# Identity products on TensorE between the stages of an eight-core attention kernel, and part of Wo's product moved

## What was changed

A helper multiplies a bf16 identity by itself, repeated over 512 columns, into a PSUM bank that nobody reads at that time. Calls of it, with a count each, are put into TensorE's program at the places below. TensorE takes its instructions in order, so each of them stands ahead of the products that follow it. The second part makes a function of Wo's product and calls it, in the attentions with `APART` (the two cross attentions), in the last unit after those steps of k > 0 whose plan has only tiles of the first pass left (which are over by then) or nothing; what has not been done then follows behind the unit as before.

```diff
+def keep_busy(nc, const, bank, count):
+
+    for _ in range(count):
+        nc.tensor.matmul(bank, const["identb"][:], const["identb"][:].unsqueeze(1).broadcast_to([P, CH // P, P]), start=True, stop=True)
...
@@ project, TensorE @@
             if not turned:
                 for k in range(KT):
+                    if side and k > 1:
+                        keep_busy(nc, const, ps_y[:, KEPT - 1, :], 2)
                     turn(0, k)
+                if side:
+                    keep_busy(nc, const, ps_y[:, KEPT - 1, :], 2)
+            if early:
+                pe.wait_ge(first_x_loaded[0], 16)
+                keep_busy(nc, const, ps_first[:, 0, :], 7)
...
             if side:
                 side.tensor(pe, fill["end"])
+            if early:
+                pe.wait_ge(tile_done, 11)
+                keep_busy(nc, const, ps_first[:, 0, :], 3)
@@ attention, TensorE @@
+            wo_done = []
+
+            def wo_product(k, r):
+                if not wo_done:
+                    pe.wait_ge(s_done, (UNITS - APART) * NS)
+                    pe.wait_ge(row_done, UNITS)
+                    wait_from(pe, w_done, len(to_split))
+                if k == KT - 1:
+                    pe.wait_ge(last_done, r + 1)
+                elif r == 0:
+                    pe.wait_ge(o_done, k + 1)
...
                     if n in PIECE_BEHIND:
                         ending.tensor(pe, 1)
+                pe.wait_ge(first_done, NS - 2)
+                keep_busy(nc, const, ps_s[:, 1, 0, :], 14)
+            if AHEAD:
+                keep_busy(nc, const, ps_t[:, 0, :], 3)
+            if side:
+                keep_busy(nc, const, ps_od[:].rearrange("p a b -> p (a b)"), 6)
             for i in range(1 if APART else NS + 1):
+                if side and i == NS:
+                    keep_busy(nc, const, ps_od[:].rearrange("p a b -> p (a b)"), 8)
                 use(i)
                 if side and i < NS:
                     side.tensor(pe, fill["tiles"][i])
-            if side:
+            if APART:
+                keep_busy(nc, const, ps_t[:, 0, :], 4)
+            if side:
+                keep_busy(nc, const, ps_od[:].rearrange("p a b -> p (a b)"), 4)
                 pe.wait_ge(side.evicted, side.at["pe"])
...
+                    if APART and (u, k) < (0, LEAD):
+                        keep_busy(nc, const, ps_d[:], 3)
+                    if side and (u, k) < (0, 2):
+                        keep_busy(nc, const, ps_od[:].rearrange("p a b -> p (a b)"), 3)
+                    if APART and u == LAST and k > 0 and all(kind == "use" for kind, _ in plan[u][k]):
+                        wo_product(*divmod(len(wo_done), tiles))
...
-            for k in range(KT):
-                if k < KT - 1:
-                    pe.wait_ge(o_done, k + 1)
-                for r in range(tiles):
...
+            while len(wo_done) < KT * tiles:
+                k, r = divmod(len(wo_done), tiles)
+                if APART and (k, r) == (KT - 1, 0):
+                    keep_busy(nc, const, ps_t[:, 0, :], 5 * tiles - 1)
+                mm = wo_product(k, r)
             mm.then_inc(y_ready, 1)
@@ close_attention, TensorE @@
                 side.tensor(pe, sum(fill))
+                keep_busy(nc, const, side.ps[:, 1, :], 14)
@@ close_and_feed, TensorE @@
+            keep_busy(nc, const, ps_h[:, 0, :], 18 if closing_norm else 2)
             for k in range(KT):
+                if k > 1:
+                    keep_busy(nc, const, ps_h[:, 0, :], 2)
                 wait_from(pe, x_done, k - 1)
...
                 mm.then_inc(x_turned, 1)
+            keep_busy(nc, const, ps_h[:, 0, :], 4)
             pe.wait_ge(x_done, KT)
...
             output(FT - 1)
+            if out is None:
+                keep_busy(nc, const, ps_h[:, 0, :], 8)
```

More of the change, by code:

```diff
@@ L1344, in last_sums @@
                     mm.then_inc(d_done, 1)
+            wo_done = []
[8 more added lines that the diff above has]
+                    pe.wait_ge(o_done, k + 1)
+                rows = slice(r * P, (r + 1) * P)
+                for i, (stationary, moving) in enumerate(((o_hi[:, k, rows], wo_hi[:, k, :]), (o_hi[:, k, rows], wo_lo[:, k, :]),
+                                                          (o_lo[:, k, rows], wo_hi[:, k, :]))):
+                    mm = nc.tensor.matmul(ps_y[:, r, :], stationary, moving, start=(k == 0 and i == 0), stop=(k == KT - 1 and i == 2),
+                                          skip_group_check=True)
+                wo_done.append((k, r))
+                return mm
             if side:
@@ L1378, in _ @@
                 pe.wait_ge(side.lo_done, side.ITEMS.index("wo1") + 1)
-            pe.wait_ge(s_done, (UNITS - APART) * NS)
-            pe.wait_ge(row_done, UNITS)
-            wait_from(pe, w_done, len(to_split))
-            for k in range(KT):
-                if k < KT - 1:
-                    pe.wait_ge(o_done, k + 1)
-                for r in range(tiles):
[L1387 to L1393, removed]
+            while len(wo_done) < KT * tiles:
[3 more added lines that the diff above has]
+                mm = wo_product(k, r)
             mm.then_inc(y_ready, 1)
```

## The computation

```python
# layer 0
q, k, v = x @ Wq + bq, ctx @ Wk + bk, ctx @ Wv + bv
x = x + softmax(q k^T / sqrt(32)) v @ Wo + bo
x = x + gelu(x @ W1 + b1) @ W2 + b2            # 512 -> 2048 -> 512
# layer 1
x = layernorm(x + self_attention(x, mask))      # sa_*
x = layernorm(x + cross_attention(x, ctx))      # ca_*
x = layernorm(x + relu(x @ w1 + b1) @ w2 + b2)
```

## Baseline

| | before |
|---|---|
| runs (us) | 834.37, 834.87, 858.9 |
| profiled execution (us) | 833.69 |
| its span, slowest core (us) | 832.0 |
| spans of the 8 cores (us) | 820.0 to 832.0 |
| TensorE busy | 739.3 us, 89% |
| TensorE weight loads | 512.8 us, 62% |
| VectorE, ScalarE, GpSimd busy | 53%, 46%, 50% |
| mean granted TensorE clock, slowest core | 0.944 |
| DMA | 99.77 MB, mean 120 GB/s |

### Its profile

One profiled execution on the slowest core, in us unless ns is written; L12 is line 12 of the kernel. 1 busy time (PEld: TensorE's weight loads), 2 busy tenths in 40 slices (PEclk: granted clock), 3 DMA queues, 4 the chain that ended last, 5 costly groups with the idle time before them and its releaser, 6 DMA issues. The chain is left out here.

```text
span 832.0 us, 11580 instructions; the slowest of 8 cores (820.0 to 832.0 us)
## 1 busy us (share of the span) xinstructions
PE 739.3 (89%) x4419; PEld 512.8 (62%) x4419; DVE 441.0 (53%) x652; ACT 382.2 (46%) x714; POOL 417.6 (50%) x236
## 2 busy tenths in 40 slices
PE   4999999689999999987999798779797999995994
PEld 3888887554444444335999686546675666553883
DVE  2345442477877888615343223444577676316553
ACT  4422322025666666664643331345333666663651
POOL 4311001156889778892445284554433667782440
PEclk9999999879999999998999999699896999998898
DMA  6998778940333321302651355750899082002520
GB/s 179 275 283 168 192 181 113 252 120 5 87 91 91 91 72 23 98 2 68 198 166 37 126 191 89 168 149 1 190 215 197 11 189 102 1 2 89 165 89 30
DMA packets 56172, 99.77 MB, mean 120 GB/s; under 512 B 6054, under 2 KB 31526, under 8 KB 53030
## 3 DMA queue, kind: packets, MB, share of 16 engines
q1 hardware_dynamic: 56108, 98.95, 47.2%
HBM read 76.45 MB, written 22.28 MB: 119 GB/s over the span
## 5 line engine op out<-in xcount | busy, mean ns | idle before, releaser
L1189 POOL TENSOR_TENSOR attn_pair<-attn_prob 128x768 f32<-128x768 f32 (+1 forms) x98 | 198.4, 2032 | 85.6 <-ACT attn_prob L1414 66.1
L1414 ACT ACTIVATE attn_prob<-attn_ps_t 128x384 f32<-128x384 f32 (+1 forms) x384 | 181.2, 524 | 110.9 <-PE attn_ps_t L1267 107.0
L1500 DVE TENSOR_REDUCE attn_mx<-sums 128x1 f32<-128x1024 f32 x132 | 157.9, 1216 | 57.2 <-PE sums L1218 56.5
L1267 PE MATMUL attn_ps_t<-attn_early_q_st,attn_early_k_st 99*128 99x384 f32 (+1 forms) x512 | 138.7, 363 | 10.4 <-ACT attn_prob L1414 7.2
L1267 PEld LDWEIGHTS attn_ps_t<-attn_early_q_st,attn_early_k_st 99*128 99x128 f32 x512 | 82.0, 195 | 105.6 <-ACT attn_prob L1414 86.6
L1218 PE MATMUL sums<-attn_early_k_st,attn_early_q_st 96*128 96x512 f32 x264 | 88.3, 429 | 0.7 <-DVE attn_mx L1500 0.7
L1982 POOL TENSOR_TENSOR ff_w_lo<-feed_attn,ff_w_hi 128x1024 fp32r<-128x1024 f32 x16 | 41.0, 2563 | 46.3 <-ACT ff_w_hi L1922 46.3
L1962 DVE TENSOR_TENSOR ff_h_lo<-ff_h,ff_h_hi 128x384 fp32r<-128x384 f32 (+1 forms) x32 | 31.9, 998 | 57.9 <-ACT ff_h L1936 57.9
L741 ACT ACTIVATE ctx_t_hi<-ctx_ps_y,columns 128x512 fp32r<-128x512 f32 (+1 forms) x36 | 24.3, 677 | 81.6 <-PE ctx_ps_y L686 68.7
L277 POOL MEMSET attn_early_k_st<- 3x4096 f32 (+1 forms) x4 | 17.5, 4364 | 86.1 <-DVE ctx_t_lo L780 80.3
L780 DVE SCALAR_TENSOR_TENSOR ctx_t_lo<-ctx_ps_y,columns,ctx_t_hi 128x512 fp32r<-128x512 f32 (+1 forms) x36 | 26.2, 735 | 63.9 <-ACT ctx_t_hi L741 63.9
(11 more groups left out here) (261 smaller groups left out, 1474.7 us busy)
## 6 DMA issues: line engine op xcount, KB each, us to landing
attn_early_k_st<-k_hi SPq DMA_DIRECT2D x64, 256.0 KB, 8.1
k_hi<-ctx_t_hi SPq DMA_DIRECT2D x32, 256.0 KB, 6.2
k_lo<-ctx_t_lo SPq DMA_DIRECT2D x32, 256.0 KB, 7.6
attn_early_k_st<-k_lo SPq DMA_DIRECT2D x32, 256.0 KB, 7.8
feed_attn<-in_L_xattn_W SPq DMA_DIRECT2D x16, 512.0 KB, 6.0
feed_attn<-in_L_xattn_w SPq DMA_DIRECT2D x16, 512.0 KB, 3.9
piece_stage<-in_ctx SPq DMA_DIRECT2D x8, 512.0 KB, 4.4
ctx_x<-in_ctx SPq DMA_DIRECT2D x3, 1024.0 KB, 10.1
```

The costliest lines, as they stand in the source:

```text
L1189: nc.gpsimd.tensor_tensor(pair[:, pair_slot(n), :], prob[:, slot_of(u, 2 * p), :], prob[:, slot_of(u, 2 * p + 1), :], ALU.add).then_inc(pa ...
L1267: mm = nc.tensor.matmul(to, k_slot(slot)[0:ROWS, g, k * P:(k + 1) * P], q_st[0:ROWS, slot, g * queries:(g + 1) * queries], start=True, sto ...
L1414: nc.scalar.activation(prob[:, slot_of(u, k), j * BANK:(j + 1) * BANK], ps_t[:, j, 0:BANK], ACT.Exp, scale=SCALE).then_inc(exp_done, 1)
L1500: nc.vector.reduce_max(mx[:, u % 2, n:n + 1], tile, AX.X).then_inc(s_done, 1)
```

## A guess before measuring

TensorE was taken to bound the kernel, idling at stage seams and then running at half clock. From 834.9 us, 20 for the clock and 1 for Wo's part came off, 1 for identities was added: 815 us, between 804 and 828.

## Timing with the edit

The kernel now needs 0.81% less time.

| | before | after |
|---|---|---|
| median of 8 runs (us) | 835.73 | 829.9 |
| ratio of after to before, 95% interval | | 0.9919 [0.9899, 0.9940] |
| profiled execution (us) | 833.69 | 829.96 |
| its spans over the 8 cores (us) | 820.0 to 832.0 | 814.2 to 828.0 |
| granted clock of the 8 cores | 0.941 to 0.948 | 0.972 to 0.985 |

What follows compares the result with a forecast made beforehand.

Steps and rivals of the forecast that it cites:

- The clock would be restored: Behind the stage seams, where the granted clock was 0.50 to 0.67, identity products would hold the clock across the seams.
- The missing clock: Busy stretches behind the seams: busy time times missing clock share is what it costs; 27 us bound, 20 us taken.
- five windows: Windows of 10 us behind the seams, priced at 4.7, 3.0, 3.6, 4.9 and 2.9 us, together 19.1 us.
- the edges: Edges of the half-clock stretches and three shorter dips: some 8 us more by the same reckoning, an estimate.
- The identities would fall into idle time: Identity products put at the seams would fall into TensorE's idle time and cost 1 us or less in all.
- Wo's part: Wo's products moved into the last unit: most absorbed, but the last division behind it stands bare; net gain 1 us.
- the forecast's idle slots: Last unit: TensorE idle about 1.4 us in 10, some 4 us over the unit, absorbing most of the moved work.
- The way in which it would end within 2%: Second cross attention's first unit may wait for keys and VectorE, seams with most waits lose clock: 824 us; within 2% 0.33.

## Looking back

### Why the prediction was wrong

The prediction was 815 us, 804 to 828; measured were 829.9 us, 0.8% below the kernel before and just outside that range.

**The clock would be restored: right.** The time at 1.2 GHz fell from 82 to 26 us per core, and the mean granted clock rose from 0.94 to 0.98. The Trainium skill, in "TensorE: Matmul & The Clock Gate", Part 1, says that the throttled state is the default, that activity releases it, and that the ratio of its activity monitor was measured at two values only. The clock records of the eight profiled executions agree on the values: 1.0 and 0.5, nothing between.

**The missing clock would be worth TensorE's busy time times the share missing, 19 us in five windows and 27 with the edges, of which three quarters would come: wrong, and this is the step that failed.** A busy TensorE at half clock was taken for the bound of its stretch. The clock itself came back as forecast: TensorE's busy time at 1.2 GHz fell from 64.8 to 22.4 us per core (clock records and busy times of the two profiles, identities counted in), and half of the difference, 21 us, is what the forecast's rule gives for it. The time fell by 5.8 us, of which some 4 came from the identities. The main cause is that something else was close behind TensorE in four of the five stretches that the forecast counted; only at the head of the first feed forward did 1.9 us of the counted 3.0 come. In the first unit of the first cross attention VectorE's maxima took 2.36 us for each pair and VectorE stood only 0.2 to 0.3 us between most pairs while TensorE ran at half clock, 2.5 us in all. On cores that kept the full clock without any identity in the unit it took 11.6 us instead of 14.6: 3.0 us, where 4.7 were counted in one 10 us window alone. That VectorE was the next bound of this stretch is shown, not argued: with its maxima of that unit cut to half the columns the stretch fell to 9.6 us, and that of the other cross attention from 16.1 to 13.8. At the head of the last feed forward layer the clock saved 2.3 us on 24 products and 1.8 us went to a wait for VectorE's low parts, the first of which took 1.68 us instead of 0.44 beside an instruction of GpSimd. In the self attention TensorE then waited 3.7 us for keys; with or without identities its first part took 20.4 to 23.3 us, and 20.6 and 20.7 without any in the kernel. For these two stages the cause is read from the waits; no run took it away.

**The identities would fall into idle time and cost 1 us or less: wrong, by some 3 us.** Thirty of them stand between real products in the first units of the two cross attentions. On cores whose clock held either way they cost 13.1 - 11.6 and 17.6 - 16.1, 1.5 us in each, so the second unit's gain, 1.4 us at best against the mean before (17.5 us), was all taken back. Another 0.9 us went to those between the turns of the rows in the last feed forward (with the move of Wo's products alone, without any identity, these turns took as long as before). But they cannot just be dropped: without them the clock fell on five of eight cores in the first unit, and those cores took 14.1 to 15.7 us. That kernel as a whole, at 0.9890 [0.9858, 0.9923] of the one before, is not told apart from the change's 0.9919 [0.9899, 0.9940].

**Wo's part would bring 1 us net: right in size.** Alone it took the time to 0.9979 [0.9951, 1.0008] of the kernel before; its stretches add to 1.9 us. Its reason was another than the forecast's idle slots, so the size is in part luck. The last unit gained 1.7 us, nearly all of it because the moved products kept the clock up in it (the one core whose clock did not fall there before took 18.5 us, all eight with the move 18.4), and 0.5 were lost again behind it, where GpSimd's last sums of pairs ended TensorE's wait. The idle time of some 4 us that was counted in the unit was too much for its length: 1.4 in 10 over 20.1 us are 2.8.

**The way in which it would end within 2%** was named in the prediction: the first unit would wait for keys and VectorE instead of the clock, 824 us. It had the cause. It was priced at half of the bound, and it was made the exception at one stage when, with other waits of the same kind, it was the rule at four.

### What to carry to other kernels

Before pricing a slow clock by busy time times the share missing, look at the gaps of the engine that TensorE feeds in that very stretch: if VectorE stands only 0.2 us in 2.6, a TensorE of twice the speed wins about 0.2, whatever TensorE's busy share says. (In the unit measured here the gaps added to 2.5 us and the full clock gave 3.0.) Filler products belong into a true wait; between real products they cost nearly half of what they take or more as soon as the clock holds without them (1.5 us of 3.3, and 2.4 to 2.9 with VectorE out of the way), so they are best put into the seam, counted to its length, and tried one place at a time by the length of the stage in every core, since the whole time of eight cores does not resolve 1.5 us.

Real work moved into a stage's idle slots can hold the clock without filler: here it did so on all eight cores.

### What the runs showed of the hardware

- The clock fell on some cores and not on others in the same kernel and the same execution (three cores held it in the first unit and five lost it, twice), with stretches of 11.6 and 15.7 us. The longer one, with 10.2 us at half clock in it, is worse than the 14.6 us of the kernel before with 11.6, so the time at half clock alone does not give the length. Why was not followed up.
- VectorE's maxima over 128x1024 in PSUM took 1.14 to 1.18 us each one behind another, and over 128x512 0.65 us. The Trainium skill, in "VectorE: DVE Perf Modes", The perf-mode tier table, says that tensor_reduce has only its slowest mode; here the time near halves with the columns, and no run tried another type, so the mode itself is not shown.
- VectorE's low parts (two float32 tensors of 128x256 in SBUF, subtracted) took 0.41 to 0.43 us when GpSimd was idle at their start (64 of 64 in the last feed forward, before and after), and up to 2.62 us when it was at work, two of the long ones, of 1.68 and 2.61 us, ending 0.3 us behind its instruction.
- The same stage of the same code differs between executions by 3 us where TensorE waits for transfers (20.4 to 23.3 us, mean of the cores), and by 0.1 us where it does not (91.6 or 91.7 us for the body of the second cross attention in every profile).
